# Pair 0 sequence by sequence up to its scores, roots started by Ln and Exp, and orders laid anew, in an audio tower on eight cores

## The diff under test

Up to its scores, pair 0 is now two parts, its first and second sequence: attention's output, the first norm, the gate, the experts (with half as many columns an instruction), the second attention's queries, keys and head transposes are done once for each; pairs 1 to 3 stay whole, so stages are numbered 0 to 4. The scores of the first four chunks need the first sequence alone, and pair 0's scores go through a PSUM bank pair of their own. A root's first value comes from ScalarE: Ln of the variance plus epsilon, Exp of -0.5 times that, and its Square; VectorE makes one Newton round of two instructions, and what that round leaves as a factor is taken by the multiplication behind it. All roots are made so, the q and k norms' too. Each engine's list is written out anew, stage by stage, and so are the counts of picks.

```diff
+def pair_of(n):
+    return max(n - 1, 0)
+def places(n):
+    if n < 2:
+        return [(2 * n + t, t, n) for t in range(2)]
+    return [(2 * t + u, t, u) for t in range(2) for u in range(2)]
+def own(n):
+    return slice(2 * n, 2 * n + 2) if n < 2 else slice(0, 4)
+def columns(n):
+    return slice(T * n, T * n + T) if n < 2 else slice(0, 2 * T)
...
+PE_ORDER = """
+rows:0.0 x:0.16 x:1.16 x:2.16 x:3.16 x:4.16 tok:1.4 rows:0.1 rows:0.2 rows:0.3 tok:1.5 rows:0.4 rows:0.5 a:0.0
+rows:0.6 rows:0.7 a:0.1 a:0.2 a:0.3 tok:1.12 a:0.4 tok:1.13 a:0.5 tok:2.0 a:0.6 a:0.7 tok:2.1 a:0.8 a:0.9 tok:2.2
+y0T:0 tok:2.3 yn0T:0 a:0.10 proj0:0 tok:2.4 a:0.11 a:0.12 hn1T:0 tok:2.5 a:0.13 gate:0 a:0.14 a:0.15 a:0.16 a:0.17
+gT:0 x:0.0 x:0.1 y0T:1 x:0.2 x:0.3 yn0T:1 x:0.4 x:0.5 proj0:1 x:0.6 x:0.7 rows:1.0 x:0.8 x:0.9 x:0.10 hn1T:1
+rows:1.1 x:0.11 gate:1 x:0.12 rows:1.2 x:0.13 x:0.14 x:0.15 rows:1.3 tok:2.12 x:0.17 rows:1.4 rows:1.5 gT:1 rows:1.6
+moeT:0 x:1.0 rows:1.7 x:1.1 x:1.2 v0:1 x:1.3 x:1.4 x:1.5 hn2T:0 x:1.6 x:1.7 qk1:0 x:1.8 x:1.9 tok:2.13 x:1.10 x:1.11
+x:1.12 x:1.13 x:1.14 x:1.15 a:1.0 x:1.17 a:1.1 moeT:1 a:1.2 fheads:0 a:1.3 a:1.4 score:0.0 a:1.5 score:0.1 a:1.6
+a:1.7 score:0.2 hn2T:1 a:1.8 score:0.3 qk1:1 a:1.9 a:1.10 a:1.11 a:1.12 a:1.13 a:1.14 a:1.15 fheads:1 a:1.16 a:1.17
+score:0.4 score:0.5 score:0.6 score:0.7 y0T:2 rows:2.0 rows:2.1 yn0T:2 rows:2.2 rows:2.3 proj0:2 rows:2.4 rows:2.5
...
+DVE_ORDER = """
+nt:1 sc:1 yn:0 h1:0 lg:0 G:0 yn:1 h1:1 nt:2 lg:1 G:1 mx:0 nh:0 fq:0 sc:2 mx:1 max:0.0 max:0.1 max:0.2 nh:1 max:0.3
+fq:1 max:0.4 max:0.5 max:0.6 max:0.7 yn:2 h1:2 lg:2 G:2 nt:3 sc:3 mx:2 nh:2 yn:3 h1:3 max:1.0 max:1.1 max:1.2
...
                 def up(e):
...
-                    pe.matmul(bank(e % 2)[:, 0:2 * T], w1e[:, e, :], hn1T_room[:], start=True, stop=True)
-                    pe.matmul(bank(2 + e % 2)[:, 0:2 * T], pick[:, e, :], gT_room[:], start=True, stop=True)\
+                    pe.matmul(bank(e % 2)[:, c], w1e[:, e, :], hn1T_room[:, c], start=True, stop=True)
+                    pe.matmul(bank(2 + e % 2)[:, c], pick[:, e, :], gT_room[:, c], start=True, stop=True)\
...
-                o = ps_s[k % 2]
+                o = ps_s[k % 2] if i else ps_vx
...
+            def root(x, y, t, tag, i):
+                steps = act_root[tag]
+                act.activation(y, x, ACT.Ln, bias=eps[0:TP, int(tag == "b"):int(tag == "b") + 1], scale=1.0 / COUNT[tag]).then_inc(*steps.step("log"))
+                act.wait_ge(*steps.of("log", i))
+                act.activation(y, y, ACT.Exp, scale=-0.5).then_inc(*steps.step("root"))
+                act.wait_ge(*steps.of("root", i))
+                act.activation(t, y, ACT.Square).then_inc(*steps.step("square"))
...
-            def rounds(x, y, t, tag, i, steps):
-                for r in range(3):
-                    dve.scalar_tensor_tensor(t, y, -0.5, y, ALU.mult, ALU.mult).then_inc(*steps.step(f"{tag}_n{r}a"))
-                    fill()
-                    dve.wait_ge(*steps.of(f"{tag}_n{r}a", i))
-                    dve.tensor_tensor(t, t, x, ALU.mult).then_inc(*steps.step(f"{tag}_n{r}b"))
-                    fill()
-                    dve.wait_ge(*steps.of(f"{tag}_n{r}b", i))
-                    dve.scalar_tensor_tensor(y, t, 1.5, y, ALU.add, ALU.mult).then_inc(*steps.step(f"{tag}_n{r}c"))
-                    fill()
-                    dve.wait_ge(*steps.of(f"{tag}_n{r}c", i))
+            def newton_round(x, y, t, tag, i, steps):
+                n = COUNT[tag]
+                dve.wait_ge(*act_root[tag].of("square", i))
+                dve.scalar_tensor_tensor(t, x, n * EPS[tag], t, ALU.add, ALU.mult).then_inc(*steps.step(f"{tag}_slope"))
+                fill()
+                dve.wait_ge(*steps.of(f"{tag}_slope", i))
+                dve.scalar_tensor_tensor(y, t, -3.0 * n, y, ALU.add, ALU.mult).then_inc(*steps.step(f"{tag}_root"))
+                fill()
+                dve.wait_ge(*steps.of(f"{tag}_root", i))
...
-                dve.tensor_tensor(hn0[:], cen[:], over(lnt[:, 4, :]), ALU.mult).then_inc(*dve_a.step("hn0"))
+                    dve.scalar_tensor_tensor(hn0[:], cen[:], ROOT_SCALE["a"], over(lnt[:, 0, :]), ALU.mult, ALU.mult).then_inc(*dve_a.step("hn0"))
```

More of the change, by code:

```diff
@@ L97, in of, with parsed, in_order @@
         return self.stage[name].of(name, i)
+def parsed(token):
+    what, _, at = token.partition(":")
+    at, _, k = at.partition(".")
+    return what, int(at or 0), int(k or 0)
+def in_order(tokens):
+    return [parsed(token) for token in tokens.split()]
 def newton(x):
-    return [f"{x}_guess"] + [f"{x}_n{r}{c}" for r in range(3) for c in "abc"]
+    return [f"{x}_slope", f"{x}_root"]
 def ln_steps(x):
-    return [f"{x}_st", f"{x}_mv", f"{x}_cen", f"{x}_var"] + newton(x)
+    return [f"{x}_st", f"{x}_mv", f"{x}_cen"] + newton(x)
 PE_TOK = ["xT", "tok0", "tok1", "tok2", "tok3", "conv", "hn0T", "qk0"]
@@ L229 @@
[L229 to L236, removed]
+DVE_CHOOSE = [f"ch{k}" for k in range(13)]
+PE_ORDER = """
+rows:0.0 x:0.16 x:1.16 x:2.16 x:3.16 x:4.16 tok:1.4 rows:0.1 rows:0.2 rows:0.3 tok:1.5 rows:0.4 rows:0.5 a:0.0
@@ L754, in rest @@
                     if i + 2 < PAIRS:
                         pe.wait_ge(*act_a.of("qk0s", i + 2))
-                    if i:
-                        pe.wait_ge(*act_s.of("v1c", i - 1))
-                    pe.wait_ge(*act_f.of("moec", i))
-                    for m in range(4):
-                        t, u = m // 2, m % 2
-                        last = pe.matmul(ps_x[0:TP, D * m:D * m + D], moe[:, T * u + TP * t:T * u + TP * t + TP], twice_ident[:],
-                                         start=True, stop=True)
@@ new lines, in moe_T, with turned_hn2, queries_keys1 @@
+                last.then_inc(*pe_f.step("moeT"))
+            def turned_hn2(n):
+                pe.wait_ge(*dve_f.of("hn2", n))
+                to_features(hn2, chain_bank(n), n).then_inc(*pe_f.step("hn2T"))
+            def queries_keys1(n):
+                pe.wait_ge(*act_f.of("hn2Tc", n))
+                rows = slice(D * n, D * n + D) if n < 2 else slice(0, P)
+                w = P if n < 2 else 2 * P
+                for t in range(2):
+                    o = chain_bank(n)[0:TP, w * t:w * t + w].rearrange("p (k c) -> p k c", k=2)
+                    last = pe.matmul(o, hn2T[rows, TP * t:TP * t + TP], w_qkv1[rows, 0:2, rows], start=True, stop=True)
+                last.then_inc(*pe_f.step("qk1"))
@@ new lines, in first_heads_T @@
+            def first_heads_T(n):
+                pe.wait_ge(*dve_p1.of("q1_3", n))
+                pe.wait_ge(*act_p1.of("k1_3", n))
+                if n == 0:
+                    pe.wait_ge(*act_a.of("v0c", 1))
+                    pe.wait_ge(*act_a.of("qk0s", 2))
+                else:
+                    pe.wait_ge(*act_s.of("sc3b", 0))
+                for side in range(2):
+                    for p in range(4):
+                        for m, t, _ in places(n):
+                            c = T * p + TP * t
+                            src = z1[:, side, m, 2 * p:2 * p + 2].rearrange("p h s d -> p (h s d)")
+                            last = pe.transpose(ps_vx[:, side].bitcast(BF16)[:, c:c + TP], src, ident_b[0:TP, 0:TP])
+                    last.then_inc(*pe_f.step(("qT", "kT")[side]))
@@ L789, in heads_T, with to_features @@
                     last.then_inc(*pe_f.step(f"kqT{f}"))
-            def to_features(src, dst):
+            def to_features(src, dst, n=2):
+                if n < 2:
+                    for m, t, _ in places(n):
+                        o = dst[D * n:D * n + D, TP * t:TP * t + TP]
+                        if n:
+                            last = pe.matmul(o, src[:, m, :], ident[0:TP, 0:TP], start=True, stop=True)
+                        else:
+                            last = pe.transpose(o, src[:, m, :], ident[0:TP, 0:TP])
+                    return last
                 for t in range(2):
@@ new lines, in _ @@
+            mixed = [experts(n) for n in range(PAIRS + 1)]
+            stages = {"a": lambda i, k: attended[i](k), "x": lambda n, k: mixed[n](k), "rows": rows0, "tok": first,
+                      "score": scores1, "val": values1, "ffz0": lambda i, _: back_ffz(i, 0), "ffz1": lambda i, _: back_ffz(i, 1)}
+            alone = {"y0T": y0T, "yn0T": yn0T, "proj0": proj0, "hn1T": turned_hn1, "gate": gate, "gT": turned_gates,
+                     "moeT": moe_T, "hn2T": turned_hn2, "qk1": queries_keys1, "fheads": first_heads_T, "heads": heads_T,
+                     "v0": first_v0, "v1": v1, "y1T": back_y1T, "yn1T": back_yn1T, "proj1": back_proj1, "h3T": back_h3T,
+                     "route": back_route, "spread": spread, "ffo": back_ffo, "ffT": back_ffT}
@@ L1043, in _ @@
+            for what, at, k in in_order(PE_ORDER):
+                if what in alone:
+                    alone[what](at)
+                else:
+                    stages[what](at, k)
         @block.scalar
@@ new lines, in gexp, with gTc, expert @@
```

(174 more changed lines are left out.)

1049 lines of the change are left out of this document (423 added, 626 removed), and 27 rows, old and new, of tables (FILLS, MIDDLE_ORDER).

## The computation

```python
h = tok(x, W_in, W_out, conv_filter, stride=2)             # tanh layers, a square, a strided convolution
h = h + attn0(layernorm(h))                                # 32 heads of 2, causal, q and k by RMS norm
h = h + moe0(layernorm(h))                                 # 16 experts, top 2, layernorm of x + moe with gamma, beta
# attn1: 8 heads of 8, q and k by layernorm over the 8 features of a head
attn = einsum('bhnd,bhmd->bhnm', q, k) * scale             # 188 x 188 a head
_, top_idx = top_k(attn, int(N * 0.3))                     # the 56 largest of each row
attn = softmax(attn + mask)                                # all others out
h = h + attn1(layernorm(h))
h = h + ffn1(layernorm(h))                                 # router, the top 93 tokens of a sequence, gelu
```

## Baseline

| what | before |
|---|---|
| time, median of 3 | 746.73 us (746.59 to 748.69) |
| the profiled execution | 748.5 us, span of its slowest core 747.0 us |
| cores' spans | 741.7 to 747.0 us |
| busy: TensorE (PE) | 463.7 us, 62% |
| busy: VectorE (DVE) | 602.4 us, 81% |
| busy: ScalarE (ACT) | 369.7 us, 49% |
| busy: GpSimd (POOL) | 173.1 us, 23% |

### Its profile

One profiled execution on the slowest core, in us unless ns is written; L12 is line 12 of the kernel. 1 busy time (PEld: TensorE's weight loads), 2 busy tenths in 40 slices (PEclk: granted clock), 3 DMA queues, 4 the chain that ended last, 5 costly groups with the idle time before them and its releaser, 6 DMA issues.

```text
span 747.0 us, 14453 instructions; the slowest of 8 cores (741.7 to 747.0 us)
## 1 busy us (share of the span) xinstructions
PE 463.7 (62%) x3608; PEld 271.3 (36%) x3608; DVE 602.4 (81%) x2849; ACT 369.7 (49%) x843; POOL 173.1 (23%) x195
## 2 busy tenths in 40 slices
PE   3449848897447896645598965379533444853243
PEld 1326534344334344434344543134222222532121
DVE  6550441456599999989999999899999999999767
ACT  2134546646766464676566765565514740431111
POOL 4000022541202454320242230145222100021200
PEclk9966967969557998855599985579555555555555
DMA  6000000000000000000000000000000000000000
GB/s 196 11 1 1 2 1 1 1 2 3 0 2 2 0 3 2 1 1 2 1 2 1 3 3 0 1 2 1 1 1 1 1 1 0 1 1 1 0 5 16
DMA packets 1758, 5.17 MB, mean 7 GB/s; under 512 B 162, under 2 KB 1038, under 8 KB 1548
## 3 DMA queue, kind: packets, MB, share of 16 engines
q1 hardware_dynamic: 1676, 4.25, 1.8%
HBM read 3.86 MB, written 0.39 MB: 6 GB/s over the span
## 4 chain that ended last, share of the span: by engine, by line
DVE 37%; PE 25%; issue 20%; ACT 10%; POOL 5%; DVEq 1%; DMA 1%; ACTq 0%; POOLq 0%; SPq 0%
DVE w_s L1973 9%; DVE m L1968 6%; PE ps_s L725 4%; PE ps_s L630 2%; PE ps_y L738 2%; DVE m L1953 2%; PE ps_y L654 2%; DVE lnt L1704 2%; PE ps_s L639 1%; PE ps_v L859 1%; ACT w_s L1266 1%; POOL e_s L1521 1%; DVE lnt L1707 1%; ACT w_s L1251 1%; DVE lnt L1701 1%
## 5 line engine op out<-in xcount | busy, mean ns | idle before, releaser
L1973 DVE MATCH_REPLACE8 w_s<-m,w_s 128x188 f32<-128x188 f32 x672 | 222.4, 343 | 0.0
L1968 DVE MAX8 m<-w_s 128x8 f32<-128x188 f32 x576 | 173.0, 348 | 0.2 <-issue 0.2
L1521 POOL TENSOR_TENSOR e_s<-e_s,w_s 128x564 f32<-128x564 f32 x32 | 44.1, 1380 | 250.4 <-ACT w_s L1266 250.4
L1512 POOL TENSOR_TENSOR hp<-hrg 128x376 f32<-128x376 f32 x64 | 63.0, 995 | 104.7 <-ACT hrg L1203 104.3
L847 PE MATMUL ps_u<-pack_tok,e_s 128*128 128x128 f32 x64 | 25.1, 393 | 95.0 <-POOL e_s L1521 60.8
L1165 ACT ACTIVATE e<-ps_s 128x752 f32<-128x752 f32 x64 | 51.0, 797 | 39.6 <-PE ps_y L658 32.2
L725 PE MATMUL ps_s<-hn1T,pack_up 128*128 128x376 f32 x128 | 59.9, 553 | 8.1 <-ACT w_s L1251 8.1
L1274 ACT COPY pt<-ps_u 128x380 f32<-128x380 f32 x64 | 30.2, 472 | 59.7 <-PE ps_u L849 59.3
L1266 ACT ACTIVATE w_s<-w_s,nmax 128x188 f32<-128x188 f32 x96 | 36.4, 445 | 42.6 <-DVE w_s L1973 42.5
L1973 DVE MATCH_VALUE_LOAD w_s<-m,w_s 128x8 f32 x672 | 56.4, 84 | 0.2 <-issue 0.2
L1201 ACT ACTIVATE hrg<-ps_s,pack_down 128x376 f32<-128x376 f32 x64 | 37.1, 579 | 34.8 <-PE ps_s L726 33.5
(11 more groups left out here) (298 smaller groups left out, 1016.1 us busy)
## 6 DMA issues: line engine op xcount, KB each, us to landing
pack_up<-in_up SPq DMA_DIRECT2D x1, 1160.5 KB, 12.1
x_in<-in_x SPq DMA_DIRECT2D x4, 187.5 KB
pack_attn<-in_attn SPq DMA_DIRECT2D x1, 666.5 KB, 9.5
pack_down<-in_down SPq DMA_DIRECT2D x1, 585.5 KB, 13.1
out<-x_in SPq DMA_DIRECT2D x4, 94.0 KB
pack_tok<-in_tok SPq DMA_DIRECT2D x1, 322.0 KB, 4.5
pack_taps<-in_taps SPq DMA_DIRECT2D x1, 275.4 KB
hsum<-in_rows SPq DMA_DIRECT2D x1, 2.5 KB
```

The costliest lines, as they stand in the source:

```text
L1512: pool.tensor_tensor(hp[:, e % RING, :], hr[:, e % RING, :], hg[:, e % RING, :], ALU.mult).then_inc(*pool_f.step(f"hp{e}"))
L1521: pool.tensor_tensor(e_s[:, k], e_s[:, k], w_s[:, k], ALU.subtract).then_inc(*pool_t.step(f"kept{k}"))
L1968: dve.max(m8[:, k, t, :], w_s[:, k, t, :]).then_inc(*dve_t.step(f"k{k}r{r}m{t}"))
L1973: dve.match_replace(w_s[:, k, t, :], m8[:, k, t, :], w_s[:, k, t, :], NEG)\
```

## Timing with the edit

Change in run time: -6.4%.

The kernel after takes 699.77 us, median of 4 runs (698.18 to 702.35), against 747.54 us of the kernel before beside it: a ratio of 0.9364, 95% interval 0.9331 to 0.9396. The profiled execution took 702.35 us, with a span of 700.8 us on its slowest core. The prediction was 692 us, 664 to 718.

The account below looks back on a forecast made before the run. VectorE was taken to bound the kernel from its first pick on: start 163 + picks 508 - 27 saved + 8 added + tail 43 = 695 us, put at 692 us for waits perhaps filled, range 664 to 718 us.

Parts of the forecast that it names:

- The start: First pick on VectorE, 195.8 us before, predicted at 160 to 166 us: 30 to 36 us gained.
- 117.6 - 15 + 18: First sequence's experts: start some 15 us before pair 0's 117.6 us, take about 18 us instead of 35; output turned near 128.
- three roots on ScalarE as a brake: Chain from turned output to first pick: needs three ScalarE roots, so shrinks little, from 43 to about 35 us.
- VectorE's work: VectorE from the first pick on: 508 us before, 27 us off for cheaper roots, 8 us added.
- The 8 us: Second sequence's own small VectorE instructions, done after the first pick, were to cost about 8 us.
- about the same: Tail after the last pick: predicted unchanged, 43 us.
- The sum: Whole kernel: start of the picks, VectorE's work from there and the tail, 163 + 508 - 27 + 8 + 43 = 695 us.
- waits that would be filled: VectorE's idle 18 us among the picks: new counts may fill part, so 692 us was said instead of 695.
- the prediction's way to the other side: ScalarE's table changes for every root queue the chains, pairs 1 to 3 lack ready scores: about 760 us; chance of slower 0.07.

## Looking back

### Why the prediction came out right, and which of its terms did not

**The main cause.** From its first pick to the end of its last, VectorE is busy for some 95% of the time, so the end follows from when the picks start and from what VectorE has to do from there. On the slowest core the picks start 30.1 us sooner (165.7 against 195.8 us). In the mean of the eight cores they start 27.0 us sooner, VectorE has 17.5 us less to do in the stretch of the picks (471.6 against 489.1 us) and stands idle for 3.1 us more, and the tail behind the last pick is 5.9 us shorter: 47.2 us of span. Two runs show that the start carries through to the end. With other work put ahead of the first pick in the kernel after, the picks started 34.9 us later in the mean of the cores and the span grew by 34.5, to a median of 734.35 us against 699.77; with pair 0's first scores held back, the picks started 10.5 us later and the span grew by 8.9 (711.40 us). By these, 85 to 99%, the 27.0 us are worth some 23 to 27 of the 47.2 us of span, which is an estimate from those two runs. The rest is VectorE's shorter work and the shorter tail.

**The start: right in size, its make-up not.** The prediction had the first sequence's experts start some 15 us sooner than pair 0's did and take 18 us instead of 35, their output turned near 128 us, and 35 us from there to the first pick, at 160 to 166 us. The experts started 16.5 us sooner (101.07 against 117.62) and took 24.9 us; their output was turned at 125.99 us, and the first pick came 39.7 us behind it, at 165.7. So the experts and the chain behind them were put too short, by 7 and 5 us. The prediction's own terms, 117.6 - 15 + 18, give 121 us where it wrote 128, and it gave no reason for the difference, which happens to cover the first of these misses: that the 128 held is in part luck. The prediction also credited the sequence-by-sequence work alone and took three roots on ScalarE as a brake. With the old roots put back into the kernel after, the experts started as soon (102.2 us in the mean of the cores, against 102.4), but the first pick came 6.3 us later, at 172.8 against 166.5: 20.6 of the 27.0 us are that kernel's without the new roots, and 6.3 came with them, on the way from the experts to the first pick. On a chain that nothing fills, the old root's instructions start 0.26 to 0.27 us apart, 2.90 us a root in the tail, against 1.53 us of the new one. Three such roots make some 4 us, an estimate from those two; what the others come from is not shown.

**VectorE's work: the saving right, a term missed and one too large.** The prediction took some 25 us off for the layer norms' roots and several more for the rest, net 27, and added 8 for the second sequence's instructions: 19 us off the stretch of 508. The roots' part holds: VectorE's busy time between first and last pick fell by 25.4 and 26.4 us with the new roots alone, at two sets of places in ScalarE's list, and rose by 28.2 with the old ones put back. The 8 us do not show: with the choices of tokens put back behind the last pick, that busy time is 32.2 us below the kernel before, 6 to 7 more than the new roots alone take off; where these come from is not shown. What the prediction overlooked is that the new order brings the choices of tokens of three pairs into the stretch, 39 instructions with 18.1 us summed. So VectorE's work in the stretch fell by 16.7 us on the slowest core, and with 6.5 us more of idle time the stretch fell by only 10.2; in the mean of the cores these are 17.5, 3.1 and 14.4. With the choices put back the stretch is 484.5 us, 24 less than before.

**The tail: "about the same" missed.** It fell from 42.7 to 36.8 us. With the choices put back behind the last pick it was 41.2, so they are 4.4 of the 5.9 us. With the new roots alone it was 41.2 too, so the last root's shorter chain is the other 1.5. The two misses, a stretch 9 us longer (498.3 against the sum's 489) and a tail 6 us shorter than said, partly cancel, and that is luck too. The sum said 695 us, and the span is 700.8. The text said 692 for waits that would be filled; instead the idle time in the stretch rose, from 18.6 to 21.8 us in the mean of the cores and from 19.8 to 26.3 on the slowest, and the time came to 699.77.

**What the sum hid.** It treats the roots and the orders as terms that add, and they do not. With the new roots alone, placed late in ScalarE's list, the kernel took 766.21 us, 20 us more than before; placed sooner, 743.26 us, where VectorE had 26.4 us less to do and stood idle for 24.2 us more. With the old roots in the new orders, whose lists were laid for the new ones, it took 764.12 us. So the prediction's way to the other side, chains queueing behind ScalarE, is real: in the slower of the runs with the new roots alone, one root's statistics were ready at 407.3 us and ScalarE came to its Ln at 421.3. In the kernel after VectorE waits for ScalarE's layer-norm roots for only 4.9 us in the stretch of the picks. The prediction put that way down to table changes. But the two runs with the new roots alone have 15 table loads each and are 23 us apart, so there the place in the list decided. In the kernel after there are 17 loads against 8 before, 1.283 us each, so some 11.5 us more on an engine that is busy for 404.4 of 700.8 us.

What stays open is the share of the lists by themselves: no run had the old roots and pair 0 sequence by sequence with lists and counts laid for them.

### What to carry to other kernels

Where one engine is busy from some point to the end, ask first how soon that point can come, and cut the first unit of work in two if its first half can reach it alone. Work taken off that engine is worth its time only if what it waits for instead stands early enough in the other engine's list; lay the list anew together with the move. And when a list is written out anew, look for work that changes sides of the point from which the sum counts.

### What the runs showed of the hardware

The 32 roots of the kernel after take far fewer than 32 table loads. These are the loads that stand at the line of the Ln, for all roots, and the groups of Ln, Square and Exp of the layer norms' 23 roots:

```profile
L1416 ACT ACT_TABLE_LOAD x6 | 7.7, 1283 | 3.7 <-DVE mv L1682 3.7
L1416 ACT ACTIVATE lnt<-mv,eps 94x4 f32<-94x4 f32 (+1 forms) x23 | 6.9, 301 | 12.5 <-DVE mv L1682 12.4
...
L1420 ACT ACTIVATE lnt<-lnt 94x4 f32<-94x4 f32 (+1 forms) x23 | 4.8, 207 | 2.4 <-ACT lnt L1418 0.4
L1418 ACT ACTIVATE lnt<-lnt 94x4 f32<-94x4 f32 (+1 forms) x23 | 4.8, 207 | 2.1
```

Only six loads stand before an Ln, and none before the Exp or the Square behind it. The Trainium skill, "ScalarE: Activation LUTs", section "Table sets: the hidden batching unit", says that an Ln followed by an Exp takes one table load, as one set holds both; the trace agrees. The Trainium skill, "ScalarE: Activation LUTs", section "What ACT_TABLE_LOAD costs", has about 1283 ns for the load, which the trace shows too, and about 1380 ns of drain beside it. Here one load began at 262.55 us, right behind the instruction before it, and the Ln at 263.85 (in the kernel before with the new roots alone, timeline of ScalarE), 1.30 us in all; the measurement decides.

```profile
262.07 0.46 ACT L1211 COPY hrg<-ps_s 128x376 f32<-128x376 f32 x1
262.55 1.28 ACT L1387 ACT_TABLE_LOAD   x1
...
263.85 0.30 ACT L1387 ACTIVATE lnt<-mv,eps 94x4 f32<-94x4 f32 x1
```
